# Gathers of expert tiles issued one tile earlier, index copies moved from GpSimd to VectorE

## The chip, the cores and the metric

One core of a Trainium2 chip runs the whole program in one launch. The metric is device time in microseconds from the start of the program to its end. TensorE is the matrix engine (PE in the profile), VectorE is DVE, ScalarE is ACT, GpSimd is POOL, and SyncE is SP.

## The reference, cut to what matters

A batch of 32 sequences of 112 tokens of 256 numbers goes through a cross attention and then through a mixture of eight experts. Only the second half matters here:

```
logits = flat @ router_w.T + router_b            # 3584 tokens, 8 experts
topk_vals, topk_idx = top_k(logits, 2)
topk_w = softmax(topk_vals)
for e in range(8):
    cw = sum(where(topk_idx == e, topk_w, 0))
    y = gelu(flat @ w1[e].T + b1[e])             # 256 -> 1024
    y = y @ w2[e].T + b2[e]                      # 1024 -> 256
    out = out + y * cw[:, None]
out = layernorm(out + hidden_states) * ln_w + ln_b   # then added to x
```

All arithmetic is float32. Each token is needed by two experts only.

## The kernel before, in words

The program has four blocks, one after the other, each with its own instructions on all engines: attention (to about 700 us of the profile), routing (to about 750 us), experts (to about 1188 us) and combining (to the end). The blocks are split by barriers. The change is in the expert block alone.

Routing sorts the 7168 pairs of token and expert by expert and pads every expert to whole tiles of TS = 256 slots, which makes NT = 35 tiles. It leaves two index tables in SBUF: `take` says for each slot which row of the DRAM tensor `rows` (the normalised tokens) is to be read, `put` says which row of the DRAM tensor `y` gets the slot's result. A tile has SUB = 2 blocks of 128 slots, so it has two columns of each table.

The expert block is a software pipeline over tiles. `expert_steps` (L1083) calls each engine's `step(i, ...)` for i from -1 to NT: the first steps and the last ones are written out, those between run as a hardware loop of two steps per turn. In step i:

- TensorE (L1214) first transposes the gathered rows of tile i + 1 into the PSUM tensor `tb` (`transpose`, L1204, L1210: four matmuls against the identity, which wait for `rows_in`, the landing of that tile's gather). Then it runs 96 matmuls in eight rounds: in each round six of the first layer of tile i (L1242 to L1244, into `hb`) and six of the second layer of tile i - 1 (L1256 to L1258, into `yb`). The numbers are split into a high and a low float16 half, hence three matmuls for one product.
- ScalarE (L1280) turns `hb` into `g` with Gelu.
- VectorE (L1289) splits `tb` into the halves of `xt` (L1297, L1299), splits `g` into `hh` and `hl` (L1306, L1308, four times a tile) and at the end of the step adds the bias of tile i - 1 and writes `ys` (L1318, twice), after which it raises `y_out`.
- GpSimd (L1185) gathers tile i + 2 (`gather`, L1155: a copy of the tile's two columns of `take` into the small buffer `take_now`, L1162, a wait for that copy, then two indirect DMAs, L1166), then scatters tile i - 1 (`scatter`, L1169: wait for `y_out`, a copy of two columns of `put` into `put_now`, L1174, a wait for that copy, two indirect DMAs, L1178), then adds a bias to one sequence of `X` (L1192), which is work for the last block.

GpSimd takes its instructions in order. The scatter of step i waits for the end of TensorE's step i and of VectorE's work on `ys`, so the gather of step i + 1, which stands behind it, is issued only after that. Its rows are needed by TensorE at the head of step i + 2.

The buffers `xr` (gathered rows), `take_now`, `put_now`, `ys`, `hh` and `yb` exist twice and are used by the parity of the tile. The semaphores that matter: `turned` counts transposed tiles, `take_set` and `put_set` count copies of indices, `rows_in[u]` and `y_stored[u]` count landed gathers and scatters of a parity.

Of the kernel before, what the change touches and what calls it, by code (L numbers as in the profile page):

```python
# [1082 lines left out]
def expert_steps(eng, step):  # L1083


    def edge(i):
        step(i, i % 2, 0 <= i < NT, 1 <= i, i + 1 < NT, i + 2 < NT)
    for i in (-1, 0, 1, 2):
        edge(i)
    pairs = (NT - 5) // 2  # L1090
    with eng.Fori(0, pairs) as j:
        for u in range(2):
            step(j * 2 + (3 + u), 1 - u, True, True, True, True)
    for i in range(3 + 2 * pairs, NT + 1):
        edge(i)


def expert_block(nc, sems, ctx, t, keep, rows, y):
# [35 lines left out]
    y_stored = [sem(f"y_stored{u}") for u in range(2)]  # L1134
    take_first, take_set, put_set = sem("take_first"), sem("take_set"), sem("put_set")

# [16 lines left out]
    @block.gpsimd  # L1153
    def _(pool):
        def gather(i, u):  # L1155

            if isinstance(i, int) and i < 2:
                nc.gpsimd.tensor_copy(take_now[:, u, :], blocks(take, i)).then_inc(take_first, 1)
                pool.wait_ge(take_first, i + 1)
            else:  # L1160
                pool.wait_ge(turned, i - 1)
                nc.gpsimd.tensor_copy(take_now[:, u, :], blocks(take, i)).then_inc(take_set, 1)  # L1162
                pool.wait_ge(loaded, 48)
                pool.wait_ge(take_set, i - 1)
            for s in range(SUB):
# [3 lines left out]
        def scatter(i, u):  # L1169

            if not isinstance(i, int) or i >= 2:
                pool.wait_ge(y_stored[u], by_parity(i - 2, u))
            pool.wait_ge(y_out, i + 1)
            nc.gpsimd.tensor_copy(put_now[:, u, :], blocks(put, i)).then_inc(put_set, 1)  # L1174
            pool.wait_ge(loaded, 48)
            pool.wait_ge(put_set, i + 1)
            for s in range(SUB):
# [7 lines left out]
        def step(i, u, first, second, turn, load):  # L1185
            if load and (not isinstance(i, int) or i >= 0):
                gather(i + 2, u)
            if second:
                scatter(i - 1, 1 - u)
            if not isinstance(i, int) or 3 <= i < B + 3:  # L1190

                nc.gpsimd.tensor_tensor(X[:, i - 3, :], X[:, i - 3, :], ln_b[:], ALU.add).then_inc(biased, 1)  # L1192

        expert_steps(pool, step)
# [92 lines left out]
    def _(dve):  # L1287
        V = nc.vector
        def step(i, u, first, second, turn, load):  # L1289
            w = 1 - u  # L1290
            if turn:
                dve.wait_ge(turned, i + 2)

                if not isinstance(i, int) or i >= 1:
                    dve.wait_ge(h_done[FP - 1], i)
                high, low = (xt[:, w, k * HALVES:(k + 1) * HALVES].rearrange("p q n -> p (q n)") for k in range(2))
                V.tensor_copy(high, tb[:]).then_inc(x_hi, 1)  # L1297
                dve.wait_ge(x_hi, i + 2)
                V.tensor_tensor(low, tb[:], high, ALU.subtract).then_inc(x_lo, 1)  # L1299
# [10 lines left out]
            if second:  # L1310
                e2 = dve.value_load(tile_expert[0:1, bass.ds(i - 1, 1)], min_val=0, max_val=E - 1)
                dve.wait_ge(y_done, i)
                if isinstance(i, int) and i == 1:
                    dve.wait_ge(loaded, 48)
                if not isinstance(i, int) or i >= 3:
                    dve.wait_ge(y_stored[w], by_parity(i - 3, w))
                for s in range(SUB):
# [326 lines left out]
```

## Time and profile before

| | us |
|---|---|
| median of three runs | 1260.0 |
| lowest, highest | 1259.72, 1263.72 |
| span of the profiled execution | 1260.2 |
| expert block in it, about | 755 to 1188 |
| TensorE busy in that stretch | 393.17 of 433 |
| VectorE busy | 238.71 |
| ScalarE busy | 117.52 |
| GpSimd busy | 181.82 |

The profiled execution's time is read from its span, 1260.2 us, as no time around it is shown; it lies 0.2 us above the median. Busy time of TensorE counts each matmul from its start to its modelled end, and the matmuls overlap, so the share says that it was occupied and not that it was at its peak. "Idle before, releaser" in a row is the time for which the engine had nothing running before that instruction, and what ended it. A row "DMA_INDIRECT" on GpSimd is the time in which GpSimd writes the descriptors; the data land later.

### The profile page before, as it was taken

The page shows a single profiled execution, that of the slowest core. Times are in us where ns is not written, and L with a number is a line of the kernel's source. Part 1 is how long each engine was busy: PE and PEld are TensorE (multiplying, and loading weights), DVE is VectorE, ACT ScalarE, POOL GpSimd, SP SyncE. Part 2 cuts the span into 40 slices and gives each one's busy share as a digit, 9 for nine tenths or more (in the row PEclk, how much of TensorE's full clock was granted, in tenths as well). Part 3 has the DMA queues.
Part 4 walks back from the last instruction along what each step waited for, and adds up shares of the span by engine and source line. Part 5 has one row for each costly group of instructions (what it writes and reads, how often), then busy time and mean ns, then how long its engine had stood idle before and what let it go on. Part 6 is the DMA issues. An engine that isn't in the chain of part 4 may idle for free. (4 is left out here: it accounts for less than half of the span.)

```text
span 1260.2 us, 32311 instructions
## 1 busy us (share of the span) xinstructions
PE 1063.0 (84%) x10438; PEld 771.6 (61%) x10439; DVE 845.7 (67%) x2431; ACT 577.7 (46%) x1243; POOL 440.5 (35%) x497
## 2 busy tenths in 40 slices
PE   2599999999999999999999118999999999899471
PEld 1355556566666656666665117888888888778451
DVE  5676877777777777777775775555555556545278
ACT  3356666666666666666666002222222222222143
POOL 2232323232232323323230152444444444442355
PEclk9699999999999999999999558999999999999786
DMA  9645555555555655655542611111111111111395
GB/s 228 149 128 149 152 152 161 137 164 161 153 168 148 166 141 170 164 156 164 160 131 63 250 61 46 45 48 42 42 50 42 45 46 43 49 39 28 86 262 149
DMA packets 131791, 149.34 MB, mean 119 GB/s; under 512 B 37333, under 2 KB 117538, under 8 KB 130594
## 3 DMA queue, kind: packets, MB, share of 16 engines
q1 hardware_dynamic: 124002, 130.06, 37.8%
q0 software_dynamic: 6720, 18.36, 4.7%
q10 hardware_dynamic: 1024, 0.35, 0.2%
q8 instruction: 25, 0.41, 0.1%
q14 instruction: 20, 0.16, 0.0%
HBM read 94.03 MB, written 54.35 MB: 118 GB/s over the span
## 5 line engine op out<-in xcount | busy, mean ns | idle before, releaser
L577 DVE CUSTOM_DVE_ANT_0 sa<-sa,mask_add 112x375 f32<-112x375 f32 x512 | 270.2, 569 | 43.3 <-PE sa L744 42.6
L416 ACT ACTIVATE pt<-sb 125x448 f32<-125x448 f32 x384 | 208.3, 543 | 132.0 <-PE sb L759 128.6
L1280 ACT ACTIVATE g<-hb,b 128x256 f32<-128x256 f32 x280 | 117.3, 470 | 298.8 <-PE hb L1244 298.8
L744 PE MATMUL sa<-stack 96*112 96x375 f16 x512 | 168.2, 348 | 32.1 <-DMA stack<-spill 22.0
L1306 DVE CAST hh<-g 128x512 f16<-128x512 f32 x140 | 67.0, 478 | 156.1 <-ACT g L1280 155.8
L1242 PE MATMUL hb<-xt,w1h 128*128 128x256 f16 x560 | 153.9, 275 | 1.7 <-DVE xt L1299 1.7
L1244 PE MATMUL hb<-xt,w1l 128*128 128x256 f16 x560 | 154.1, 275 | 0.0
L1243 PE MATMUL hb<-xt,w1h 128*128 128x256 f16 x560 | 154.0, 275 | 0.0
L1256 PE MATMUL yb<-w2h,hh 128*128 x560 | 153.1, 273 | 0.0
L1257 PE MATMUL yb<-w2l,hh 128*128 x560 | 153.1, 273 | 0.0
L1258 PE MATMUL yb<-w2h,hl 128*128 x560 | 153.0, 273 | 0.0
L756 PE MATMUL sb<-mb,sel 126*128 126x448 bf16 x384 | 137.1, 357 | 13.8 <-DMA mb<-neg_top 12.4
L771 PE MATMUL ot<-pt,vt 125*17 125x112 f32 x3072 | 142.5, 265 | 0.4 <-ACT pt L416 0.2
L350 POOL TENSOR_TENSOR ctl<-ct,cth 128x750 f16<-128x750 f32 x32 | 51.7, 1617 | 257.4 <-ACT cth L401 257.2
L759 PE MATMUL sb<-stack 96*128 96x224 f16 x768 | 137.7, 260 | 0.0
L744 PEld LDWEIGHTS sa<-stack 96*112 96x112 f16 x512 | 64.8, 130 | 77.0 <-issue 26.1
L759 PEld LDWEIGHTS sb<-stack 96*128 96x128 f16 x768 | 76.3, 99 | 46.9 <-issue 0.8
L1308 DVE TENSOR_TENSOR hl<-g,hh 128x512 f16<-128x512 f32 x140 | 100.6, 718 | 4.8
L771 PEld LDWEIGHTS ot<-pt,vt 125*17 125x17 f32 x3072 | 52.8, 95 | 70.3 <-issue 64.9
L1166 POOL DMA_INDIRECT xr<-rows,take_now x70 | 73.3, 1047 | 38.3 <-POOL take_now L1162 26.7
L1178 POOL DMA_INDIRECT y<-ys,put_now x70 | 71.1, 1016 | 40.1 <-POOL put_now L1174 27.6
L365 POOL TENSOR_TENSOR qm<-qf,keep 128x448 f32<-128x448 f32 x32 | 36.2, 1130 | 123.1 <-ACT qf L439 123.1
(224 smaller groups left out, 2231.0 us busy)
## 6 DMA issues: line engine op xcount, KB each, us to landing
stack<-spill SPq DMA_DIRECT2D x192, 149.8 KB, 3.2
w_in<-in_w SPq DMA_DIRECT2D x32, 512.0 KB, 4.7
ct<-in_ctxT SPq DMA_DIRECT2D x32, 375.0 KB, 3.3
spill<-kh SPq DMA_DIRECT2D x64, 187.5 KB, 3.6
w_halves<-w_out SPq DMA_DIRECT2D x32, 256.0 KB, 3.3
spill<-qh SPq DMA_DIRECT2D x64, 112.0 KB, 2.5
y<-y SPq DMA_DIRECT2D x16, 448.0 KB, 11.0
spill<-kl SPq DMA_DIRECT2D x32, 187.5 KB, 3.8
```

The lines of the kernel that those rows point to most:

```text
L416: nc.scalar.activation(pt[0:KC, n % 4, :], sbk[n % NS][0:KC, 0:HG * S], ACT.Exp, scale=SCORE_SCALE).then_inc(b_exp[n], 1)
L577: V.tensor_tensor_reduce(sa[h % NA][0:S, 0:T], sa[h % NA][0:S, 0:T], mask_add[:], 1.0, -3.0e38, ALU.add, ALU.max, top[:, u, h:h + 1]).then ...
L744: MM(sa[h % NA][0:S, 0:T], stack[:, u, h // 2, T + q:T + q + S], stack[:, u, h // 2, 0:T], start=True, stop=True).then_inc(a_scored[h], 1)
L756: MM(sbk[n % NS][:, 0:HG * S].rearrange("p (h s) -> p h s", h=HG), sel[:], mb[:, w, g * HG:(g + 1) * HG, c, :], start=True, stop=False)
L759: last = MM(sbk[n % NS][:, 2 * S * q:2 * S * (q + 1)], stack[:, w, 2 * g + q, KC * c:KC * c + P], stack[:, w, 2 * g + q, T:ROW], start=Fal ...
L771: last = MM(ot[32 * j:32 * j + DV, g * S:(g + 1) * S], vt[:, w, c, HG * g + j, :], pt[0:KC, n % 4, j * S:(j + 1) * S], start=(c == 0), sto ...
L1242: MM(out, w1h[:, e1, a, cols], xt[:, u, a, :], start=(a == 0), stop=False)
L1243: MM(out, w1h[:, e1, a, cols], xt[:, u, HALVES + a, :], start=False, stop=False)
L1244: last = MM(out, w1l[:, e1, a, cols], xt[:, u, a, :], start=False, stop=(a == HALVES - 1))
L1256: MM(out, hh[:, w, f, tok], w2h[:, e2, f, :], start=(f == 0), stop=False)
L1257: MM(out, hh[:, w, f, tok], w2l[:, e2, f, :], start=False, stop=False)
L1258: last = MM(out, hl[:, w, f, tok], w2h[:, e2, f, :], start=False, stop=(f == FC - 1))
```

## The change

Three things change in the expert block, and the tiles stay at 256 slots.

- The copies of indices are made by VectorE. The one for the gather stands in VectorE's step i between the two instructions that split `tb`, and copies the columns of tile i + 3. The one for the scatter of tile i - 1 stands at the end of VectorE's step i, ahead of its wait for `y_done`; the wait for an old scatter (`y_stored`) moves ahead of it. The columns of tiles 0 and 1 are copied by one instruction at the block's start.
- GpSimd's step i gathers tile i + 3 instead of tile i + 2, into the buffer that tile i + 1 has just left. It waits for `take_set` alone, which VectorE raises after tile i + 1 is transposed.
- GpSimd's order in a step is gather, bias, scatter; it was gather, scatter, bias. The scatter waits for `y_out` and then issues its two DMAs at once.

As a gather now reaches three tiles ahead, one more pair of steps is written out and the loop has 14 turns instead of 15.

```diff
--- before.py
+++ after.py
@@ -1084,10 +1084,10 @@
 
 
     def edge(i):
-        step(i, i % 2, 0 <= i < NT, 1 <= i, i + 1 < NT, i + 2 < NT)
+        step(i, i % 2, 0 <= i < NT, 1 <= i, i + 1 < NT, i + 3 < NT)
     for i in (-1, 0, 1, 2):
         edge(i)
-    pairs = (NT - 5) // 2
+    pairs = (NT - 7) // 2
     with eng.Fori(0, pairs) as j:
         for u in range(2):
             step(j * 2 + (3 + u), 1 - u, True, True, True, True)
@@ -1132,7 +1132,7 @@
     h_lo = [sem(f"h_lo{k}") for k in range(FP)]
     y_done, y_out = sem("y_done"), sem("y_out")
     y_stored = [sem(f"y_stored{u}") for u in range(2)]
-    take_first, take_set, put_set = sem("take_first"), sem("take_set"), sem("put_set")
+    take_set, put_set = sem("take_set"), sem("put_set")
 
     block = ctx.enter_context(nc.Block())
 
@@ -1152,28 +1152,27 @@
 
     @block.gpsimd
     def _(pool):
+        def counted(i):
+
+            return i if isinstance(i, int) else pool.to_reg(i)
+
         def gather(i, u):
 
-            if isinstance(i, int) and i < 2:
-                nc.gpsimd.tensor_copy(take_now[:, u, :], blocks(take, i)).then_inc(take_first, 1)
-                pool.wait_ge(take_first, i + 1)
+            if not isinstance(i, int) or i >= 2:
+                taken = counted(i)
+                pool.wait_ge(loaded, 48)
+                pool.wait_ge(take_set, taken)
             else:
-                pool.wait_ge(turned, i - 1)
-                nc.gpsimd.tensor_copy(take_now[:, u, :], blocks(take, i)).then_inc(take_set, 1)
-                pool.wait_ge(loaded, 48)
-                pool.wait_ge(take_set, i - 1)
+                pool.wait_ge(take_set, 1)
             for s in range(SUB):
                 nc.gpsimd.indirect_dma_start(xr[:, u, s, :], None, rows,
                                              bass.IndirectOffsetOnAxis(ap=take_now[:, u, s:s + 1], axis=0)).then_inc(rows_in[u], 16)
 
         def scatter(i, u):
 
-            if not isinstance(i, int) or i >= 2:
-                pool.wait_ge(y_stored[u], by_parity(i - 2, u))
-            pool.wait_ge(y_out, i + 1)
-            nc.gpsimd.tensor_copy(put_now[:, u, :], blocks(put, i)).then_inc(put_set, 1)
+            made = counted(i + 1)
             pool.wait_ge(loaded, 48)
-            pool.wait_ge(put_set, i + 1)
+            pool.wait_ge(y_out, made)
             for s in range(SUB):
                 nc.gpsimd.indirect_dma_start(y, bass.IndirectOffsetOnAxis(ap=put_now[:, u, s:s + 1], axis=0),
                                              ys[:, u, s, :], None).then_inc(y_stored[u], 16)
@@ -1183,13 +1182,13 @@
         pool.wait_ge(loaded, 48)
 
         def step(i, u, first, second, turn, load):
-            if load and (not isinstance(i, int) or i >= 0):
-                gather(i + 2, u)
+            if load:
+                gather(i + 3, 1 - u)
+            if not isinstance(i, int) or 3 <= i < B + 3:
+
+                nc.gpsimd.tensor_tensor(X[:, i - 3, :], X[:, i - 3, :], ln_b[:], ALU.add).then_inc(biased, 1)
             if second:
                 scatter(i - 1, 1 - u)
-            if not isinstance(i, int) or 3 <= i < B + 3:
-
-                nc.gpsimd.tensor_tensor(X[:, i - 3, :], X[:, i - 3, :], ln_b[:], ALU.add).then_inc(biased, 1)
 
         expert_steps(pool, step)
         pool.wait_ge(biased, B)
@@ -1286,6 +1285,8 @@
     @block.vector
     def _(dve):
         V = nc.vector
+        V.tensor_copy(take_now[:].rearrange("p u s -> p (u s)"), take[:, 0:2 * SUB]).then_inc(take_set, 1)
+
         def step(i, u, first, second, turn, load):
             w = 1 - u
             if turn:
@@ -1295,6 +1296,8 @@
                     dve.wait_ge(h_done[FP - 1], i)
                 high, low = (xt[:, w, k * HALVES:(k + 1) * HALVES].rearrange("p q n -> p (q n)") for k in range(2))
                 V.tensor_copy(high, tb[:]).then_inc(x_hi, 1)
+                if load:
+                    V.tensor_copy(take_now[:, w, :], blocks(take, i + 3)).then_inc(take_set, 1)
                 dve.wait_ge(x_hi, i + 2)
                 V.tensor_tensor(low, tb[:], high, ALU.subtract).then_inc(x_lo, 1)
             if first:
@@ -1309,11 +1312,13 @@
                                     high, ALU.subtract).then_inc(h_lo[n], 1)
             if second:
                 e2 = dve.value_load(tile_expert[0:1, bass.ds(i - 1, 1)], min_val=0, max_val=E - 1)
+                if not isinstance(i, int) or i >= 3:
+                    dve.wait_ge(y_stored[w], by_parity(i - 3, w))
+                V.tensor_copy(put_now[:, w, :], blocks(put, i - 1)).then_inc(put_set, 1)
+                dve.wait_ge(put_set, i)
                 dve.wait_ge(y_done, i)
                 if isinstance(i, int) and i == 1:
                     dve.wait_ge(loaded, 48)
-                if not isinstance(i, int) or i >= 3:
-                    dve.wait_ge(y_stored[w], by_parity(i - 3, w))
                 for s in range(SUB):
                     last = V.scalar_tensor_tensor(ys[:, w, s, :], yb[w][s][:, 0:D], 1.0 / WE, b2[:, e2, :],
                                                   ALU.mult, ALU.add)
```

## Rows read from the trace of the kernel before

**Rows 1.** The page's busy time: engine, us, share of the span, instructions.

```profile
PE 1063.0 (84%) x10438; PEld 771.6 (61%) x10439; DVE 845.7 (67%) x2431; ACT 577.7 (46%) x1243; POOL 440.5 (35%) x497
```

**Rows 2.** The waits, 769.3 to 1178 us: waiter, releaser, total, times, longest.

```profile
POOL put_now L1174 <- DVE ys L1318: 163.8, 34, 15.3
PE tb L1210 <- DMA xr<-rows,take_now: 24.7, 23, 4.0
```

**Rows 3.** The timeline of TensorE, transposes: start, us, operation, idle before.

```profile
769.26 0.63 PE L1210 MATMUL tb<-ident3f,xr 128*128 128x128 f32 x4 [0.82 <-issue]
780.20 0.60 PE L1210 MATMUL tb<-ident3f,xr 128*128 128x128 f32 x4
815.32 0.66 PE L1210 MATMUL tb<-ident3f,xr 128*128 128x128 f32 x4 [1.64 <-DMA xr<-rows,take_now]
826.29 0.60 PE L1210 MATMUL tb<-ident3f,xr 128*128 128x128 f32 x4
898.45 0.65 PE L1210 MATMUL tb<-ident3f,xr 128*128 128x128 f32 x4 [1.71 <-DMA xr<-rows,take_now]
909.59 0.63 PE L1210 MATMUL tb<-ident3f,xr 128*128 128x128 f32 x4
944.71 0.65 PE L1210 MATMUL tb<-ident3f,xr 128*128 128x128 f32 x4 [0.81 <-DMA xr<-rows,take_now]
1125.47 0.66 PE L1210 MATMUL tb<-ident3f,xr 128*128 128x128 f32 x4 [2.65 <-DMA xr<-rows,take_now]
1138.11 0.60 PE L1210 MATMUL tb<-ident3f,xr 128*128 128x128 f32 x4
1151.80 0.66 PE L1210 MATMUL tb<-ident3f,xr 128*128 128x128 f32 x4 [2.60 <-DMA xr<-rows,take_now]
```

**Rows 4.** Stretches: length; PE, PEld, DVE, ACT, POOL busy; clock, DMA share, GB/s.

```profile
769.30:1084.30 315.00, 299.50 (x2700) 264.13 (x2701) 183.22 (x322) 90.12 (x216) 137.66 (x180) 1.00 0.14 44
1099.40:1111.70 12.30, 12.29 (x100) 10.71 (x101) 4.74 (x8) 2.83 (x7) 4.50 (x6) 0.88 0.19 43
1125.40:1138.10 12.70, 12.63 (x100) 10.67 (x101) 4.74 (x8) 2.86 (x7) 5.05 (x7) 0.87 0.16 41
```

**Rows 5.** The timeline of GpSimd ahead of one gather, and that gather's time to landing.

```profile
938.72 0.74 POOL L1192 TENSOR_TENSOR X<-X,ln_b 112x256 f32 x1
939.39 0.41 POOL L1162 COPY take_now<-take 128x2 uint32 x1
940.61 1.01 POOL L1166 DMA_INDIRECT xr<-rows,take_now  x1 [0.82 <-POOL take_now L1162]
941.92 0.96 POOL L1166 DMA_INDIRECT xr<-rows,take_now  x1 [0.30 <-issue]
...
DMA to landing us min/median/max: 2.7/2.8/5.8
```

**Rows 6.** The timeline of VectorE around the end of a step.

```profile
1086.23 0.76 DVE L1318 SCALAR_TENSOR_TENSOR ys<-yb,b 128x256 f32<-128x256 f32 x2 [0.26 <-issue]
1086.91 0.68 DVE L1297 CAST xt<-tb 128x512 f16<-128x512 f32 x1
...
1090.50 0.43 DVE L1306 CAST hh<-g 128x512 f16<-128x512 f32 x1 [1.12 <-ACT g L1280]
```

**Rows 7.** The timeline of GpSimd, the longest idle time between two indirect DMAs.

```profile
1091.25 1.26 POOL L1178 DMA_INDIRECT y<-ys,put_now  x1 [2.12 <-issue]
```

**Rows 8.** The timeline of VectorE in the routing block, a small copy.

```profile
748.46 0.20 DVE L1075 CAST take<-found 128x70 uint32<-128x70 f32 x1
```

**Rows 9.** The start of the expert block: GpSimd's first gather, TensorE's first transposes.

```profile
751.68 1.21 POOL L1166 DMA_INDIRECT xr<-rows,take_now  x1 [0.66 <-POOL take_now L1158]
...
758.17 1.09 PE L1210 MATMUL tb<-ident3f,xr 128*128 128x128 f32 x4 [14.08 <-DMA xr<-rows,take_now]
```

**Rows 10.** The end of the expert block: VectorE's last result, GpSimd's last scatter.

```profile
1178.80 0.76 DVE L1318 SCALAR_TENSOR_TENSOR ys<-yb,b 128x256 f32<-128x256 f32 x2 [2.99 <-PE yb L1258]
...
1180.79 0.98 POOL L1178 DMA_INDIRECT y<-ys,put_now  x1 [0.76 <-POOL put_now L1174]
```

## What the change is expected to do to the time

> **What bounds the kernel now.** I read the busy times first, then the waits of the expert block, then the timeline of TensorE, and last those of GpSimd and VectorE at the places that these led to. Over the whole program TensorE is busy 1063.0 us of 1260.2, more than any other engine [rows 1], so its gaps are where time can come from. In the expert block GpSimd waits 163.8 us for VectorE's `ys`: it has time left [rows 2]. TensorE itself has one wait of size there, 24.7 us in 23 pieces, and all of it stands in front of the transposes (L1210) for the landing of the gathered rows. A wait of the bounding engine is on the path.
>
> The timeline of the transposes gives the pace, since they stand once in each step [rows 3]. From the transposes at 769.26 to those at 1151.80 us there are 33 groups (10 of them are shown), so 32 steps in 382.54 us, or 11.95 us a step. A step that meets no wait is shorter: 815.32 to 826.29 is 10.97 us, and it begins and ends without idle time other than that ahead of 815.32. Some steps with no bracket take a little more: 898.45 to 909.59 is 11.14. And some take much more: 1125.47 to 1138.11 is 12.64 us with no wait at its end, after a wait of 2.65. The view by stretches says why: the granted clock was 0.87 in that step, 0.88 in the step of 12.3 us from 1099.4, and 1.00 over the 315 us before [rows 4]. The clock has the levels 1.2 and 2.4 GHz, so TensorE ran part of those two steps at the lower one, each time right behind a long wait for rows (the other was the longest, 4.0 us [rows 2]).
>
> Why the rows are late is seen on GpSimd [rows 5]. Behind the scatter it does the bias (0.74), the copy of indices (0.41), then 0.82 us pass, then the two indirect DMAs start at 940.61 and 941.92. The median from issue to landing is 2.8: 941.92 + 2.8 = 944.72, and this step's transposes started at 944.71 [rows 3]. The gather's chain thus begins at `y_out`, after the end of one TensorE step, and takes about as long as the next one; where it takes longer, TensorE waits.
>
> **What the change does, part by part.** *The gather one tile ahead.* It stays at the same place in GpSimd's order, right behind a scatter, but it fetches a tile that is needed one whole step later. The two issues start at about 940 in the step shown and land by 943 to 944; their rows are then read at the head of the step after next, not at 944. That is a slack of one step, about 11 us, against a wait that was at most 4.0 [rows 2]. The new wait on GpSimd, for `take_set`, is raised by VectorE after its split of `tb`: 1086.91 + 0.68 = 1087.6 plus the copy [rows 6], about 1.5 us behind the `ys` that releases the scatter. GpSimd spends over 2 us on the two issues of that scatter in the meantime (each about 1.0, with 0.30 between), so the wait is met when it gets there. Behind it in GpSimd's queue stand the bias and the scatter, which is not due for another 8 us.
>
> What the stall costs is then the difference to the pace without it. 32 x 10.97 = 351.0, and 382.54 - 351.04 = 31.5 us. It is made up of 24.7 us of idle time, of the two steps at the lower clock, (12.30 - 10.97) + (12.64 - 10.97) = 3.0, and of 3.8 that is spread over the 23 stalled steps (0.17 each), which I read as the restart of the transposes behind a wait: 0.66 us against 0.60, and a weight load that no longer runs beside the matmuls. I take all 31.5. The bounds of this term: 24.7 + 3.0 = 27.7 rounded down to 26.0 if the pace becomes 11.14 and not 10.97 (32 x 11.14 = 356.5), and 32.5 if it becomes 10.94.
>
> The Trainium skill, "TensorE: Matmul & The Clock Gate", section "What's actually happening", says that the array's clock is throttled in rest and that activity releases the throttle. By that rule, the two steps at 0.87 and 0.88 are a second bill for the wait and vanish with it; without the rule one would keep them as steps of their own and the gain would be 28.5.
>
> *Two small copies on VectorE.* The trace has no copy of 128x2 integers on VectorE. The nearest is the cast of 128x70 at 0.20 us [rows 8]; less than nothing is excluded, as the instruction is new there, and the longest that a much larger cast takes is 0.68 [rows 6]. I take 0.2 each, and 0.05 for the wait for `put_set`, so 0.45 us a step, at most 1.4. What hides it: VectorE's longest solid piece runs from `ys` at 1086.23 to the second `hh` at 1090.50, and there it is idle for 1.12 us [rows 6]; the delay of 0.45 goes into that gap. Over the step it has more: 183.22 us busy in 315 [rows 4], which is 58%. If that cover were gone, each step would cost the 0.45, 14.4 us in all. What is late next on this side is `hl`, which TensorE needs a step later, so not even 1.4 us show. The wait for `y_stored` that moves ahead of `y_done` is for a scatter issued more than a step before; it lands long before, and behind it only the copy and `ys` are queued.
>
> *GpSimd is freed* of two copies and of the idle time between copy and DMA (0.41 and 0.82 [rows 5]). Inside the block this buys nothing, since GpSimd waits 163.8 us for `ys` anyhow. At the end of the block it counts: the last `ys` ends at 1178.80 + 0.76 = 1179.56 and the last scatter starts at 1180.79, 1.23 us later [rows 10]. Now the DMA follows `y_out` directly; it would start 0.3 to 0.5 behind it, as the 0.30 between two DMAs suggests. The gain is 0.8, between 0 (if the 0.76 is a delay that any wait ahead of an indirect DMA brings) and 1.2. At the start VectorE's one copy takes the place of GpSimd's copy and of 0.66 us behind it [rows 9]; the landing at 758.17 may also hang on the loads of biases that run then, so I take 0.3, between 0 and 0.85.
>
> *The written-out steps* are two more, and the loop is shorter. Steps written out and steps in the loop ran at the same pace (10.97 in the loop, and 780.20 - 769.26 = 10.94 in a written-out step [rows 3]), so I put them at 0, within half a microsecond.
>
> **The sum.** Against the profiled execution: 1260.2 - 31.5 - 0.8 - 0.3 = 1227.6 us. It lies 0.2 above the median of the runs, so the median after should be about 1227.5 (2.6% less).
>
> **The rivals.** *A slower pace behind the wait* (B). No two steps in a row without a wait stand in the steady part, so a slower recurrence through ScalarE, VectorE and TensorE could be hidden under the stalls. For it: the step of 11.14 without a bracket [rows 3]. Against it: ScalarE and VectorE are idle in each step, and VectorE's pause of 1.12 comes in the shortest steps [rows 6]. The pace would be 11.14: 1260.2 - 26.0 - 1.1 = 1233.1.
>
> *The change doesn't reach the stall* (C): GpSimd's gather still ends just before the transposes, since something else holds it, as a wait for `take_set` that comes a step late. Then nothing moves: about 1260. The order of waits in the code speaks against it; I find no release that comes late.
>
> *GpSimd becomes the bound* (D), the case on the other side. GpSimd's cycle per tile is now bias 0.74, twice 0.8 ahead of the first DMA behind a wait, twice 0.30 between DMAs, and four issues: 2.94 + 4 x 1.0 = 6.9 us, against 10.97. The issues run beside VectorE's solid piece of work, and one gap and issue there took 2.12 + 1.26 = 3.38 us [rows 7]. If the moved copies made two of the four that long in each step the cycle would be 11.7, the pace too, and the time 1227.6 + 32 x 0.7 = 1250. With three of them it is 2.94 + 3 x 3.38 + 1.0 = 14.1, and the time 1227.6 + 32 x 3.1 = 1327. It decides from a mean issue of 2.0 us on, and the kernel is slower than before from 2.3 on. Against it: the gap of 2.12 stands once in the block, and the scatter and the gather keep their place against VectorE's work. The Trainium skill, "SBUF — State Buffer", section "SBUF: two separate sides", warns of just this: a two-port operation of VectorE locks GpSimd out, so that it can't write descriptors, and a DMA of 0.62 us took 3.1 us in its measurement. With 3.1 us on all four issues the cycle would be 15.3 us and the kernel slower by far; in this trace, with such operations beside them, issues stay near 1.0.
>
> **How the numbers follow.** The forecast has 0.82, B 0.12, C 0.02, D 0.04. Faster by over 0.3%, about what a measurement of this kernel can tell from no change, is 0.94, the same 0.02, slower 0.04. The low end takes the pace 10.94 and the largest gains at both ends: 1260.2 - 32.5 - 2.05 = 1225.7, and 0.2 for the median: 1225.5. The high end takes in B with nothing gained at the ends, 1260.2 - 26.0 = 1234.2, so 1234.5.
>
> **What would show it.** Right: no wait of the transposes for the DMA of `xr` after the first tiles, 10.97 us between transposes, a granted clock of 1.00 from 770 us to the end of the block, gathers issued a step and more ahead of their use, the last scatter about 0.4 us behind the last `ys`. B would show as a pace above 11.1 with idle time in front of the transposes or of a matmul, released by VectorE or ScalarE. D would show as indirect DMAs of 2 us and more, and as GpSimd without idle time. The prediction is wrong if any wait of TensorE of over 5 us in sum is left in the block behind its second tile.

## The result and the profile after

| | before, us | changed, us |
|---|---|---|
| median | 1259.86 (1256.41 to 1263.72, 4 runs) | 1225.62 (1222.35 to 1231.01, 4 runs) |
| span of the profiled execution | 1260.2 | 1223.3 |
| time of that execution | not listed | 1225.27 |

The ratio is 0.9727 with a 95% interval of 0.9681 to 0.9773: 34 us faster, between 29 and 40. The forecast was 1227.5. The measured median stands 0.1 above the low end of the range, 1225.5; taken by the ratio (0.9727 x 1259.86 = 1225.5) it stands on that end. So the change did what was said, and the time came out lower than the sum; the rest of this text is about where the difference lies.

First the place of the stall. The page of the changed kernel has TensorE at 1057.0 us busy, 6 less than before [rows 1], though it does the same matmuls. In the 32 steps from the transposes of tile 2 to those of tile 34 it was 357.8 before and is 351.8 now. The two steps at the lower clock are 3.0 of this difference:

```profile
PE 1057.0 (86%) x10438; PEld 772.1 (63%) x10439; DVE 847.8 (69%) x2500; ACT 577.3 (47%) x1243; POOL 426.8 (35%) x427
```

The waits of the changed kernel from 769.3 to 1150 us (waiter, releaser, total, times, longest). The line of [rows 2] in which TensorE waits for the rows is absent; the largest thing left at the transposes is an idle time of 3.7 us, in 13 pieces, ahead of their weight loads (PEld). GpSimd now waits longer for `ys` than before:

```profile
ACT g L1279 <- PE hb L1243: 253.8, 133, 2.5
POOL y L1177 <- DVE ys L1323: 178.9, 34, 9.7
...
PEld tb L1209 <- issue: 3.7, 13, 0.3
```

The timeline of the transposes, which answers [rows 3]: 10.95 us, 10.91, 10.92, and no bracket.

```profile
1068.32 0.63 PE L1209 MATMUL tb<-ident3f,xr 128*128 128x128 f32 x4
1079.27 0.60 PE L1209 MATMUL tb<-ident3f,xr 128*128 128x128 f32 x4
1090.18 0.60 PE L1209 MATMUL tb<-ident3f,xr 128*128 128x128 f32 x4
1101.10 0.60 PE L1209 MATMUL tb<-ident3f,xr 128*128 128x128 f32 x4
```

The stretches of the changed kernel, columns as in [rows 4]. The whole steady part is 352.3 us long, TensorE is busy for 351.84 of it and its granted clock is 1.00, the 2.4 GHz level. The row above it is the step before, at the block's start, and is read further down.

```profile
753.10:759.77 6.67, 5.82 (x43) 4.62 (x41) 4.68 (x9) 3.23 (x8) 1.99 (x2) 0.80 0.21 59
759.70:1112.00 352.30, 351.84 (x3200) 313.94 (x3201) 223.85 (x445) 106.98 (x256) 153.68 (x154) 1.00 0.15 46
```

GpSimd in one step of the changed kernel, to be held against [rows 5]: scatter, gather, bias, with 0.30 us between the DMAs and no copy. The second issue of the gather starts at 1087.09; its rows are read at the head of the step after next, past 1100.

```profile
1083.05 1.00 POOL L1177 DMA_INDIRECT y<-ys,put_now  x1 [5.19 <-DVE ys L1323]
1084.36 1.14 POOL L1177 DMA_INDIRECT y<-ys,put_now  x1 [0.30 <-issue]
1085.80 0.98 POOL L1168 DMA_INDIRECT xr<-rows,take_now  x1 [0.30 <-issue]
1087.09 0.97 POOL L1168 DMA_INDIRECT xr<-rows,take_now  x1 [0.30 <-issue]
1088.08 1.00 POOL L1189 TENSOR_TENSOR X<-X,ln_b 112x256 f32 x1
```

VectorE in the same step, against [rows 6]. The copy of `put` takes 0.17 us, that of `take` 0.16, and the pause ahead of the second `hh` is 0.82 us where it was 1.12: the two copies cost 0.3 us a step, in a gap.

```profile
1081.19 0.17 DVE L1317 COPY put_now<-put 128x2 uint32 x1 [0.25 <-issue]
1081.50 0.76 DVE L1323 SCALAR_TENSOR_TENSOR ys<-yb,b 128x256 f32<-128x256 f32 x2
1082.17 0.68 DVE L1298 CAST xt<-tb 128x512 f16<-128x512 f32 x1
1082.77 0.16 DVE L1300 COPY take_now<-take 128x2 uint32 x1
...
1085.46 0.43 DVE L1309 CAST hh<-g 128x512 f16<-128x512 f32 x1 [0.82 <-ACT g L1279]
```

Where did the 36.9 us between the two spans come from? The first VectorE instruction of the routing block (L988) and the first GpSimd instruction of the combining block (a memset) mark the blocks. Of the kernel before:

```profile
705.05 0.22 DVE L988 CAST before<-fixed 112x112 bf16<-112x112 f32 x1 [1.64 <-PEq L1543]
...
1188.12 0.13 POOL L1442 MEMSET minus_half<- 112x32 f32 x1 [5.07 <-POOLq L1543]
```

Of the changed kernel:

```profile
694.26 0.22 DVE L988 CAST before<-fixed 112x112 bf16<-112x112 f32 x1 [1.64 <-PEq L1548]
...
1147.86 0.13 POOL L1447 MEMSET minus_half<- 112x32 f32 x1 [5.07 <-POOLq L1548]
```

The attention block, in which nothing was changed, ended 10.79 us earlier. Routing took 44.7 us before and 44.6 now. Here and below the expert block is counted from the start of routing's last VectorE instruction (L1080) to that memset. It went from 438.39 to 408.96 us, 29.43 less, and the combining block from 72.08 to 75.44, 3.36 more. These add up to the 36.9. Only the 29.43 belong to the change on the face of it, and the experiments below ask whether that is so.

### The profile page after: what moved, and what is told of

Read it like the earlier page. It is cut to its first block and busy times, and to the rows that moved or that the text cites. A ratio compares the mean times of both kernels' runs of the same rounds, so it can differ in the third digit from the quotient of the medians.

```text
span 1223.3 us, 32276 instructions
## 1 busy us (share of the span) xinstructions
PE 1057.0 (86%) x10438; PEld 772.1 (63%) x10439; DVE 847.8 (69%) x2500; ACT 577.3 (47%) x1243; POOL 426.8 (35%) x427
## 5 line engine op out<-in xcount | busy, mean ns | idle before, releaser
L1177 POOL DMA_INDIRECT y<-ys,put_now x70 | 74.4, 1063 | 197.3 <-DVE ys L1323 178.9
L1168 POOL DMA_INDIRECT xr<-rows,take_now x70 | 69.5, 993 | 46.7 <-issue 20.6
```

## The experiments

Each line of the table is one profile. The time of its expert block, between the marks just named, is the measure, since the blocks around it scatter. "Pace part" is the time from the transposes of tile 2 to those of tile 34, 32 steps.

| kernel | expert block | pace part | waits of TensorE for `xr` in it | attention ends |
|---|---|---|---|---|
| before | 438.39 | 382.54 | 24.7 | 705.05 |
| before, again | 438.52 | 382.61 | 25.2 | 716.29 |
| changed | 408.96 | 352.25 | 0 | 694.26 |
| changed, again | 408.62 | 352.45 | 0 | 718.05 |
| tile ahead only | 409.25 | 352.22 | 0 | 721.81 |
| copies only | 424.34 | 367.69 | 14.6 | 712.57 |
| order only | 426.47 | 369.30 | 12.7 | 720.18 |
| copies and order | 415.17 | 358.68 | 3.5 | 722.55 |
| longer chain | 452.17 | 393.60 | 36.8 | 719.41 |
| two more DMAs | 435.44 | 379.12 | 22.0 | 723.48 |
| four steps a turn | 407.10 | 350.65 | 0 | 712.60 |
| more VectorE work | 410.43 | 352.92 | 0 | 713.60 |
| late bias | 405.62 | 352.21 | 0 | 706.90 |
| both new | 403.92 | 350.70 | 0 | 707.38 |

**The changed kernel and the kernel before, again.** No edit.

> The changed kernel itself, run again with five rounds beside the kernel before. Of the 36.9 us between the two profiled spans, 10.8 lie in the attention block, whose code is the same, and 3.3 go the other way in the combining block; the expert block alone is 29.5 us shorter. Theory A (the change works in the expert block alone): the expert block is again 29 to 30 us shorter than in the profile of before, the attention block ends anywhere within some 10 us, and the medians differ by 28 to 33 us. Theory B (the change also makes another block faster, by where its code or buffers lie): attention ends near 694 us again, as in the first profile of the changed kernel, and the medians differ by 34 us or more.

> The kernel before itself, for a second profile. Theory A: the expert block takes 438 us within 1 us, as in the first profile, with 24 to 26 us of waits of the transposes, and the attention block's end differs from the first profile's 705 us by as much as it does between other kernels (694 to 722 so far). Rival: the expert block of the kernel before varies by several us between executions, so that a part of the 29.5 us was chance.

On another chip the medians were 1280.78 us before (11 runs) and 1250.69 changed (6 runs), ratio 0.9775 (0.9730 to 0.9820), 30 us in the middle. The expert block repeats to 0.4 us for either kernel, on different chips. The attention block's end goes from 694 to 724 us over the fourteen profiles, whatever the kernel (from 713 to 722 on the chip of this run). Theory A stands: the change takes 29.4 to 29.9 us from the expert block, and theory B falls, as the attention block of the changed kernel ended at 718 this time. Only the 10 us that A allowed for that block were too few, as it ended 24 later than in the first profile. The 34 us of the first comparison are then the 29.6 and scatter of the rest of the program, and both intervals hold 29.6 us (0.9765). The second interval reaches from 1.8 to 2.7%, so the medians by themselves do not say whether the gain is more than 2%.

**The change taken apart.** Tile ahead only, on the kernel before (the bounds of the loop move with it as in the change):

```diff
-            if load and (not isinstance(i, int) or i >= 0):
-                gather(i + 2, u)
+            if load:
+                gather(i + 3, 1 - u)
```

> Only the gather is moved one tile ahead; the copies of indices stay on GpSimd and the order is gather, scatter, bias as before. Theory A (the stall is the gather's chain behind y_out being about as long as a step): no wait of the transposes for the gathered rows is left, 11.0 us between transposes, the time within 2 us of the changed kernel. Theory C (the freeing of GpSimd from its copies is what counts): little of the gain, 5 us or less.

Measured 1251.69 us, ratio 0.9773 (0.9741 to 0.9804), the expert block 409.25. The tile ahead alone is the whole gain, within 0.6 us of the block. What is missing is at the end: from the last transposes to the memset it takes 36.28 us, as before the change (36.32), and the changed kernel 35.84.

Copies only, on the changed kernel (the bias stands behind the scatter again):

```diff
-            if load:
-                gather(i + 3, 1 - u)
+            if not isinstance(i, int) or 0 <= i < NT - 2:
+                gather(i + 2, u)
```

> Only the copies of indices go to VectorE; the gather fetches tile i + 2 as before and the bias stands behind the scatter as before. Theory A: the chain from y_out to the landed rows was about 11.65 us long with the part of the step ahead of it (the pace of the stalled steps between 850 and 1040 us), and loses about 0.4 at the scatter and 0.9 at the gather, 1.3 in all, so it falls below the pace of 11.0: nearly the whole gain, with waits of a few us left in sum, within 4 us of the changed kernel. Rival: a chain that is waited for by each step gives back only what was cut, with the rest of the stall staying: half the gain or less.

Measured 1267.02 us, ratio 0.9897 (0.9858 to 0.9936); the block 14.1 us shorter, about half of the gain. Theory A said nearly all of it, and its size was wrong; the rival's size came. GpSimd of this kernel behind one unstalled step:

```profile
972.99 0.99 POOL L1177 DMA_INDIRECT y<-ys,put_now  x1 [6.51 <-DVE ys L1323]
974.28 1.15 POOL L1177 DMA_INDIRECT y<-ys,put_now  x1 [0.30 <-issue]
975.46 0.94 POOL L1191 TENSOR_TENSOR X<-X,ln_b 112x256 f32 x1
976.56 1.26 POOL L1168 DMA_INDIRECT xr<-rows,take_now  x1 [0.16 <-issue]
978.13 1.15 POOL L1168 DMA_INDIRECT xr<-rows,take_now  x1 [0.30 <-issue]
```

The transposes that need these rows:

```profile
981.10 0.66 PE L1209 MATMUL tb<-ident3f,xr 128*128 128x128 f32 x4 [0.81 <-DMA xr<-rows,take_now]
```

The step ahead of these transposes was unstalled and started at 969.21, the next ones start at 992.08, 10.98 us on, without a wait. So the steps alternate, 11.9 and 10.97. The chain starts at `ys`, that is at the end of the matmuls of a step, not at the transposes that follow them. It has to be done one whole step later, and a wait s ahead of that step moves its end by s. The wait after it is therefore shorter by s: wait + next wait = L - 10.97, where L is the time from the end of one step to the landing of the rows. The mean wait is half of the excess, and cutting the chain by x gives x/2 a step as long as some wait is left. My expectation had taken it one to one. The chain was also cut by less than the 1.3 us of the sum, in the steps that end with a wait. There two issues and the bias are longer (1.26, 1.15 and 0.94) than in [rows 5] (1.01, 0.96 and 0.74); in the steps between, they are not (1.00, 1.01 and 0.73 from 963 to 966 us). And the copy of `put` stands ahead of `ys`, which heads the chain: it is 0.3 us from the start of that copy to the start of `ys` (971.13 to 971.44 here, as 1081.19 to 1081.50 in the changed kernel), and `ys` ends 2.7 to 3.0 us after the end of TensorE's step, where it was 2.5 in most steps of the kernel before. Of the 14.9 us that the pace part is shorter, the waits are 10.1 and the two steps at the lower clock, which did not come, 3.0.

The Trainium skill, "SBUF — State Buffer", section "SBUF: two separate sides", has GpSimd and VectorE's two-port operations exclude one another at a port. The 0.2 to 0.3 us an instruction here agree in sign, while its measured case was 3.1 us for one DMA; the longest issue of the expert block in the fourteen profiles was 1.53 us. That the port made these instructions longer is not shown, as no run took VectorE's work away from beside them.

Order only, on the kernel before:

```diff
+            if not isinstance(i, int) or 3 <= i < B + 3:
+                nc.gpsimd.tensor_tensor(X[:, i - 3, :], ...).then_inc(biased, 1)
             if second:
                 scatter(i - 1, 1 - u)
-            if not isinstance(i, int) or 3 <= i < B + 3:
-                nc.gpsimd.tensor_tensor(X[:, i - 3, :], ...).then_inc(biased, 1)
```

> Only the order on GpSimd changes: gather, bias, scatter, so that the bias of 0.74 us no longer stands between a scatter and the next gather. Theory A: 11.65 - 0.74 = 10.9, just under the pace of 11.0, so most of the stall goes, and what is left comes from steps in which an issue is stretched by 0.5: 20 to 30 us faster than before. Rival: the bias ran in the shadow of the descriptors anyway and nothing changes, under 3 us.

Measured 1263.5 us, ratio 0.9865 (0.9836 to 0.9895); the block 12.0 us shorter. Its waits are small and in many steps; the transposes of two neighbours:

```profile
979.03 0.65 PE L1210 MATMUL tb<-ident3f,xr 128*128 128x128 f32 x4 [0.39 <-DMA xr<-rows,take_now]
990.21 0.63 PE L1210 MATMUL tb<-ident3f,xr 128*128 128x128 f32 x4
```

The chain is 0.74 us shorter, and half of that over 32 steps is 11.8; the waits fell by 12.0. Theory A's 20 to 30 us did not come, nor did the rival's 3. This result, with the last, made the rule of the half, and two runs were made to test it.

**The rule of the half.** The longer chain, on the kernel before (its `spare_x` is not used for anything):

```diff
                 nc.gpsimd.tensor_tensor(X[:, i - 3, :], ...).then_inc(biased, 1)
+                nc.gpsimd.tensor_tensor(spare_x[:], ln_b[:], ln_b[:], ALU.add)
```

> The kernel before with one more GpSimd operation behind each bias, of the same shape and 0.7 us long, on a scratch tensor. Theory D (half): a wait s of one step moves the end of that step and so shortens the next wait; wait + next wait = (time from the end of TensorE's step to the landed rows) - (pace), so the mean wait grows by half of what the chain grows: 0.37 a step, 12 us over the block, up to 16 with a step or two more at the lower clock. Rival (one to one): each step waits 0.74 longer, 24 us.

The block is 13.7 us longer than in the kernel before, again; the pace part 11.0, the waits 36.8 against 25.2. One to one falls, the half stands. (2.2 of the 13.7 lie behind the last transposes.) The chain grew by somewhat more than the 0.74 of the new instruction: in the middle of the block the second issue of the gather starts 7.75 us after the end of `ys` (median) and 6.71 in the kernel before, again.

Copies and order together, still without the tile ahead:

```diff
-            if load:
-                gather(i + 3, 1 - u)
+            if not isinstance(i, int) or 0 <= i < NT - 2:
+                gather(i + 2, u)
```

> The changed kernel with the gather of tile i + 2 in step i and not i + 3: copies on VectorE and the order gather, bias, scatter, but not the tile ahead. By theory D the excess of the chain over the pace was 1.45 us in the kernel before; the two single changes cut it by about 0.55 (copies) and 0.74 (order), so 0.16 is left, half of which is paid per step: 2.6 us over the block, and 3 to 5 us more where the 114th indirect DMA comes 2.1 us late. The expert block then takes 414 to 418 us, against 408.8 with the tile ahead. Rival (the cuts do not add): 420 us or more.

415.17 us, inside what was expected, but not by the sum that was expected. The five steps from the one with the late DMA on took 5.4 us more than in the changed kernel. The other 27 took 1.0 more, where the rule had 2.6, and only one of them has a wait (0.41). The chain was thus no longer above the pace by 0.16 in these steps but below it, and this run is no test of the half. From the end of `ys` to the second issue of the gather it is now 4.83 us (median), and 6.71 in the kernel before, so more came off than 0.55 and 0.74: without the bias between scatter and gather, the issues are back at 0.98 us. Most of what is left is one wait:

```profile
1099.81 0.66 PE L1209 MATMUL tb<-ident3f,xr 128*128 128x128 f32 x4 [2.41 <-DMA xr<-rows,take_now]
```

The step that it ends is 13.5 us long, and the next one is 12.63 at a granted clock of 0.86 instead of 11.0 at 1.00: the same pair as in [rows 3] around 1125.47. "TensorE: Matmul & The Clock Gate" of the Trainium skill, section "What's actually happening", says that the clock is throttled in rest; the granted clocks of [rows 4] agree, and this run shows the pair once more behind a wait of over 2 us, and none behind the waits under 1 us.

A long wait does not bring it each time. The longer chain, its waits of 3.78 and 3.20 us and the transposes one step behind each:

```profile
1125.53 0.66 PE L1212 MATMUL tb<-ident3f,xr 128*128 128x128 f32 x4 [3.78 <-DMA xr<-rows,take_now]
1136.51 0.60 PE L1212 MATMUL tb<-ident3f,xr 128*128 128x128 f32 x4
1150.79 1.08 PE L1212 MATMUL tb<-ident3f,xr 128*128 128x128 f32 x4 [3.20 <-DMA xr<-rows,take_now]
1163.42 0.60 PE L1212 MATMUL tb<-ident3f,xr 128*128 128x128 f32 x4
```

The step behind the longer wait takes 10.98 us at a granted clock of 1.00, the one behind the shorter 12.63 at 0.86. In the pace parts of all profiles 14 waits of over 2 us have a whole step behind them. Six of these steps ran in part at the lower level (12.3 to 13.6 us), and eight did not. One more such step stands behind a wait of 1.95 us, and none behind a shorter wait or without one. So the 3.0 us of these steps in the kernel before went with the waits, but a long wait does not cost them each time.

**The one late DMA.** In the kernel before, the wait of 4.0 us followed the gap of 2.12 us between two issues [rows 7]. Counting GpSimd's indirect DMAs of the block gives the 114th of 140 there, and also in the second profile of before and in tile ahead only, copies only, order only, copies and order, and longer chain, be it a scatter or a gather. In the changed kernel the gap at the 114th is 0.75, and 0.65 to 0.74 in its second profile and in the four kernels made from it that keep the tile ahead:

```profile
1054.24 0.98 POOL L1168 DMA_INDIRECT xr<-rows,take_now  x1 [0.75 <-issue]
```

Two more DMAs, on the kernel before:

```diff
         gather(1, 1)
+        for s in range(SUB):
+            nc.gpsimd.indirect_dma_start(ys[:, 0, s, :], None, rows, ...).then_inc(early, 16)
+        pool.wait_ge(early, 16 * SUB)
```

> The kernel before with two more indirect DMAs on GpSimd at the start of the expert block (the rows of tile 0 once more, into a buffer not yet in use, with a wait for them). In six profiles the 114th of the 140 indirect DMAs of the block came 2.1 us (0.75 in the changed kernel) after its neighbour in place of 0.3, whatever it was and when. Theory E (it goes by count): the gap stands again at the 114th, counted with the two new ones, which is a gather now. Rival (it goes by the place in the code, as when code is loaded, or by time): it stands at the same scatter as before, now the 116th.

```profile
1122.02 0.98 POOL L1179 DMA_INDIRECT y<-ys,put_now  x1 [2.11 <-issue]
```

This is the 120th of 142, a scatter. It is neither the 114th nor the instruction of before, so both theories fall. What the gap goes by stays open; the runs show only that a gap of 2.1 us comes once in a block, and at the same place each time in the two profiles of the kernel before. Its price depends on the slack. In the kernel before, the last five steps of the pace part, from the one in which it falls, took 15.10, 12.33, 13.73, 12.64 and 13.69 us, 67.5 in all, 12.5 more than five of 11.0. The other 27 steps took 11.67 on average, so about 9 of the 12.5 came with the late DMA, the two steps at the lower clock among them. In the tile-ahead kernel, with the same gap of 2.12, no step is longer.

**VectorE's cover.** More VectorE work, on the changed kernel:

```diff
                     V.tensor_copy(take_now[:, w, :], blocks(take, i + 3)).then_inc(take_set, 1)
+                    for n in range(3):
+                        V.tensor_copy(spare_now[:], tb[:]).then_inc(extra, 1)
+                        dve.wait_ge(extra, i * 3 + (n + 4))
```

> The changed kernel with three more VectorE operations in each step, copies of tb (128x512, float32 to float16) into a scratch buffer, between the copy of take and the second split of tb, each with a wait for it: about 0.7 us each, 2.1 a step. Theory G (VectorE's work lies beside TensorE's with 4 us of room in a step): no new wait of TensorE, the expert block at 408.8 within 1.5 us; the gap ahead of the second hh (0.8 to 1.1) is gone and the later ones shrink. Rival (the 1.12 us are all the cover there is, as the first sum had it): 1 us a step over, 30 us or more in the block.

VectorE in one step; the 2.13 us are the three copies, the second `hh` at 1008.21 follows with no pause, and the third, at 1009.82, has 0.46 left:

```profile
1004.29 2.13 DVE L1303 CAST spare_now<-tb 128x512 f16<-128x512 f32 x3
...
1008.21 0.42 DVE L1313 CAST hh<-g 128x512 f16<-128x512 f32 x1
...
1009.82 0.70 DVE L1313 CAST hh<-g 128x512 f16<-128x512 f32 x1 [0.46 <-ACT g L1280]
```

The block is 410.43 us, 1.5 to 1.8 more, and a little beyond what theory G gave; all of it falls in the first steps (7.45 and 11.76 us where the changed kernel has 5.33 and 10.94), where little runs ahead yet. In the steady part the steps are as before the edit. The cover was larger than the gap of 1.12 us that the prediction named: a delay may run over several gaps.

**The loop and the block's start.** Four steps a turn, on the changed kernel:

```diff
-    with eng.Fori(0, pairs) as j:
-        for u in range(2):
-            step(j * 2 + (3 + u), 1 - u, True, True, True, True)
+    with eng.Fori(0, pairs // 2) as j:
+        for u in range(4):
+            step(j * 4 + (3 + u), (3 + u) % 2, True, True, True, True)
```

> The changed kernel with four steps in each turn of the loop and seven turns. In the changed kernel the pace is 10.92 us in written-out steps, 10.95 inside a turn and 11.09 to 11.13 from one turn to the next. Theory F: the 0.15 to 0.18 is the price of going round the loop on TensorE; with half the turns it is paid 7 times and not 14, and the expert block is 1.1 us shorter: 407.6. Rival (it belongs to every second tile, by its buffers): the same alternation in all steps and 408.8 as before.

The block took 407.10 us, a little less than the 407.6 expected, and the pace part 350.65, 1.6 less than in the changed kernel. Steps inside a turn now take 10.92 (the first of them 10.94), and each fourth one 11.07 to 11.13. Going round costs TensorE 0.15 to 0.2 us. Theory F stands, and its rival falls, as every second step is no longer the longer one.

Late bias, on the changed kernel:

```diff
+        sp.wait_ge(rows_in[0], 16 * SUB)
         sp.dma_start(b2[:].rearrange("p e d -> p (e d)"), t["b2"].to_broadcast([P, E * D])).then_inc(loaded, 16)
```

> The changed kernel with the load of the second layer's bias (1 MB as it is spread to all partitions) started only when the rows of tile 0 have landed. At the start of the block the landing came 4.4 us behind the second DMA's issue and not 2.8. Theory H (the loads of the biases hold the first gather up): the first transposes start about 1.5 us earlier after the end of routing, 7.3 in place of 8.8, and the expert block is 1 to 2 us shorter. Rival (a first transfer takes that long by itself): nothing moves.

The first transposes of this kernel; routing's last VectorE instruction starts at 751.53, so they come 6.3 us later, where the two profiles of the changed kernel have 8.9 and 8.4:

```profile
757.80 1.09 PE L1210 MATMUL tb<-ident3f,xr 128*128 128x128 f32 x4 [11.88 <-DMA xr<-rows,take_now]
```

The block is 3.0 to 3.3 us shorter, more than expected: 2.1 to 2.6 at the landing, the rest in the first steps. Theory H stands.

Both edits together:

> Four steps in a turn and the late bias together. The expert block shorter by the sum of the two single results, 406 to 408 us, so about 31 to 32 us under the block of the kernel before. In the medians this shows as 2.3 to 2.6% against the kernel before, and can't be told from the changed kernel, since the attention block's scatter between executions is 10 us.

The block took 403.92 us, 34.5 less than in the kernel before. That is 4.9 less than the mean of the changed kernel's two profiles, as much as the two single gains added (1.7 and 3.2). The 406 to 408 of the expectation were too high, since both single gains were larger than expected. The median is 1234.23 us (1232.68 to 1237.65, 6 runs) beside 1270.58 before (11 runs), ratio 0.9715 (0.9670 to 0.9760). That is 2.9% less than the kernel before, 2.4 to 3.3% by the interval. Against the changed kernel only the expert block tells it apart.

## Why the prediction came out as it did

**The cause was right.** The stall at the transposes was the gather's chain behind `y_out`, the tile ahead removes all of it, and nothing took its place. The two steps at the lower clock went with it. The rivals C and D did not come: GpSimd's issues stayed at 1.0 to 1.3 us and it waits 178.9 us for `ys`. D's prices were also too high, as they counted the 0.30 us between DMAs and the gap of 2.12 for the same DMAs: two such issues would make a cycle of 11.1 us and not 11.7, three of them 13.2 and not 14.1.

**The pace was 1.2 us too good.** The sum took 10.97 for all steps. In the changed kernel the 32 steps took 352.25, 11.01 on average: 10.95 inside a turn, 11.09 to 11.13 across turns, 10.92 in written-out steps. The 0.15 for going round the loop was in the trace of before, in its unstalled steps of 11.14 to 11.18 us across a turn and hidden in the stalled ones, and I had read all of the excess as the restart of the transposes (the 0.17 a step). The restart is real too: in the kernel before, stalled steps inside a turn take 11.10 to 11.14 us without their wait, and those across a turn 11.08 to 11.14, so the two costs do not add. The restart went with the waits, the loop's part stayed. Rival B had read the step of 11.14 as a slower recurrence through the engines and priced it for all steps; the mean pace rose by a quarter of that, and four steps a turn shows that it is the loop. The term was 31.5 and measured 30.29.

**The start had the wrong sign.** I took a gain of 0.3 there; the stretch from the end of routing to the transposes of tile 2 became 1.34 us longer (0.77 in the second pair of profiles). GpSimd and TensorE at the start of the changed kernel, against [rows 9]:

```profile
740.80 1.19 POOL L1168 DMA_INDIRECT xr<-rows,take_now  x1 [13.88 <-DVE take_now L1288]
```

```profile
747.78 1.09 PE L1209 MATMUL tb<-ident3f,xr 128*128 128x128 f32 x4 [14.48 <-DMA xr<-rows,take_now]
```

The first gather starts 1.90 us after routing's last VectorE instruction (738.90), before it was 1.95 (751.68 - 749.73): VectorE's copy at the head of the block and the wait for it take as long as GpSimd's copy did. The landing hangs on the load of the bias, as late bias shows, so nothing was to be had from the issue. Up to the first transposes the changed kernel took 0.44 us more (nothing more in the second pair). The other 0.9 is the step after tile 1. It is 6.67 us long at a granted clock of 0.80 in the stretch shown above; the kernel before had 5.76 at 0.93:

```profile
763.50:769.26 5.76, 4.94 (x42) 4.19 (x41) 4.53 (x8) 3.20 (x8) 2.19 (x3) 0.93 0.20 62
```

The same step took from 5.6 to 6.5 us in the other profiles with the start of before (5.60 longer chain, 5.84 before again, 6.41 order only, 6.50 two more DMAs) and from 5.8 to 6.7 in those with the start of the changed kernel (5.83 more VectorE work, 6.19 copies only, 6.61 changed again). It follows the moment at which the granted clock rises, and the runs tie that moment to neither start; a part of the 0.9 may still be the change's.

**The end gave 0.48 and not 0.8.** The last `ys` and the last scatter of the changed kernel, against [rows 10]:

```profile
1139.03 0.75 DVE L1323 SCALAR_TENSOR_TENSOR ys<-yb,b 128x256 f32<-128x256 f32 x2 [2.83 <-PE yb L1257]
```

```profile
1140.54 0.97 POOL L1177 DMA_INDIRECT y<-ys,put_now  x1 [1.09 <-DVE ys L1323]
```

From 1139.78 to 1140.54 there are 0.76 us, where it was 1.23. The 0.76 to 0.82 ahead of an indirect DMA, which the trace of before showed behind GpSimd's own copy, comes behind a wait for VectorE too. I had named this as the bound, but at a gain of 0, though the copy and the wait behind it go in that case too, which is the 0.48; and I had taken a value near the other end. In the middle of the block the gather behind the scatter has only 0.30, as its wait is met long before.

**What the range left out is the step that failed.** The three terms give 29.43 for a forecast of 32.6: the pace gave 1.2 less than its term, the start 1.6 less and the end 0.3 less. The expert block alone would have put the time 3 us above the forecast, and it came out 2 below. What turned it round is the rest of the program, for which the sum and the range had nothing but the 0.2 us between a span and a median. The blocks that the change does not touch moved by 10.79 and 3.36 us between two profiles, and four runs of either kernel scatter over 7 to 9 us, which makes their medians uncertain by more than the 2.0 us between the forecast and the low end. So the low end, built from the costs of the edits alone, could not hold the result: the measured time stands at its very edge, though the gain in the expert block was smaller than forecast and not larger. That the median came within 2 us of the forecast is luck, three mis-sized terms against a favourable scatter. By the repeat on another chip, which has 30.1 us between the medians, the forecast of 32.6 is 2.5 too much and not 2 too little.

The 0.2 was itself a comparison of unlike things. The profiled execution of the changed kernel took 1225.27 us for a span of 1223.3, and that of the kernel before, again, 1277.26 for 1275.3: there are 2.0 us around the span. The profiled execution before thus took about 1262.2 and lay above the median by 2. This moves nothing in the forecast of the medians, as it falls out of their difference.

## What to carry to other kernels

Where a gather's chain is about as long as a step, issue it one step earlier before shortening it: the tile ahead alone gave 29 us, while the two cuts of the chain gave 12 and 14, because a wait shortens the next one and a cut is paid back by half. Slack also covers what can't be cut, here a single DMA that is 2 us late and costs five long steps. When only one block is changed, compare that block between profiles (it repeated to 0.4 us, while the end of the attention block moved by 7 to 9 us on one chip and by 29 over all chips), and put the scatter of the rest into the range.

## What the runs showed of the hardware that was not expected

- One indirect DMA of the block is issued 2.12 us after its neighbour instead of 0.30, in seven profiles of six kernels at the 114th of 140, and with two more at the start at the 120th of 142. In the changed kernel and the four made from it that keep the tile ahead, it is 0.65 to 0.75, at the 114th. Its cause is open.
- An indirect DMA on GpSimd behind a wait that is met late starts 0.76 to 0.82 us after the release, whichever engine releases it; behind another DMA it starts after 0.30.
- Going round the loop costs TensorE 0.15 to 0.2 us a turn (steps of 11.07 to 11.13 us across a turn, 10.92 to 10.95 inside one).
- Of 14 waits of TensorE of over 2 us, six were followed by a step in part at the lower clock level (12.3 to 13.6 us instead of 11.0) and eight were not, one of 3.78 us among them.
- With a load of 1 MB issued beside it, the first gather's rows were used 2.1 to 2.6 us later than with that load held back (late bias).
